# Two layers of attention and mixture of experts: the rows of split maxima are issued by GpSimd instead of SyncE

**Trace summary.** The page is one execution under the profiler, slowest core; times in us unless marked ns, Lnnn a source line. Parts: engine busy times, 40 slices in busy tenths (PEclk is TensorE's granted clock), DMA queues, the critical chain, the costliest instruction groups (busy, mean ns, idle before and its releaser), DMA issues. The chain is left out here.

```text
span 665.3 us, 14737 instructions
## 1 busy us (share of the span) xinstructions
PE 511.0 (77%) x4875; PEld 352.6 (53%) x4875; DVE 427.9 (64%) x1911; ACT 272.4 (41%) x524; POOL 185.5 (28%) x265
## 2 busy tenths in 40 slices
PE   4688998899998666489234499889899854699983
PEld 3243675577776544479212255445455643577763
DVE  8634887688867566723155288568677769888610
ACT  3251365566675222134006117557567450122241
POOL 4347411211110022278702000221111000134473
PEclk9687998899999655679757699789899855589997
DMA  5363223433310321123451402443331040002132
GB/s 162 122 175 108 66 78 122 135 103 104 104 35 2 102 54 48 29 55 38 57 139 61 143 2 84 128 135 104 105 104 34 1 117 12 11 19 27 23 41 21
DMA packets 44007, 50.05 MB, mean 75 GB/s; under 512 B 7665, under 2 KB 34994, under 8 KB 43954
## 3 DMA queue, kind: packets, MB, share of 16 engines
q1 hardware_dynamic: 34066, 32.26, 16.7%
q0 software_dynamic: 9888, 17.11, 11.2%
HBM read 35.25 MB, written 13.70 MB: 74 GB/s over the span
## 5 line engine op out<-in xcount | busy, mean ns | idle before, releaser
L1533 DVE CUSTOM_DVE_ANT_0 xn<-ps,bias 128x256 f32<-128x256 f32 x256 | 95.3, 417 | 29.7 <-issue 28.6
L664 PE MATMUL ps<-qs,ks 75*128 75x256 bf16 x512 | 103.6, 283 | 9.2 <-DMA qs<-m 9.1
L1538 DVE TENSOR_REDUCE mx<-ps 128x2 f32<-128x512 f32 x128 | 83.6, 678 | 41.4 <-PE ps L648 41.2
L648 PE MATMUL ps<-ks,qs 72*128 72x256 bf16 x512 | 102.6, 283 | 7.6 <-DMA qs<-qimg 6.9
L1191 ACT ACTIVATE pbuf<-ps 128x512 f32<-128x512 f32 x128 | 69.5, 595 | 63.6 <-PE ps L668 63.6
L1195 ACT ACTIVATE pbuf<-ps 128x1024 f32<-128x1024 f32 x64 | 65.7, 1026 | 59.6 <-PE ps L664 59.1
L2026 POOL TENSOR_TENSOR on<-oq,rec 128x64 f32<-128x64 f32 (+1 forms) x64 | 18.7, 293 | 244.1 <-DVE rec L1569 244.1
L518 PE MATMUL ps<-bias,identb 128*128 128x512 bf16 x144 | 43.9, 432 | 37.6 <-DMA on<-acc_odd 22.5
L684 PE MATMUL ps<-pbuf,vb 128*32 128x256 f32 x1024 | 71.2, 397 | 1.6 <-DVE mr L1556 1.0
L648 PEld LDWEIGHTS ps<-ks,qs 72*128 72x128 bf16 x512 | 43.0, 100 | 49.4 <-DVE mx L1538 14.2
L664 PEld LDWEIGHTS ps<-qs,ks 75*128 75x128 bf16 x512 | 50.5, 101 | 24.1 <-DMA qs<-m 10.2
(11 more groups left out here) (302 smaller groups left out, 960.7 us busy)
## 6 DMA issues: line engine op xcount, KB each, us to landing
ks<-kimg SPq DMA_DIRECT2D x96, 96.0 KB
w<-in_L_ffn_w POOLq DMA_DIRECT2D x32, 256.0 KB, 4.5
qs<-qimg SPq DMA_DIRECT2D x28, 288.0 KB
kimg<-parts SPq DMA_DIRECT2D x16, 192.0 KB, 2.7
qimg<-parts POOLq DMA_DIRECT2D x8, 192.0 KB, 3.0
qs<-m SPq DMA_DIRECT2D x96, 4.0 KB, 1.7
qimg<-parts SPq DMA_DIRECT2D x8, 192.0 KB, 5.2
qs<-qimg POOLq DMA_DIRECT2D x4, 288.0 KB, 6.7
```

The source lines that it names most:

```text
L648: mm = pe.matmul(o, qs[0:PAIRS, slot // 2, c0 + st * P:c0 + st * P + P], ks[0:PAIRS, slot // 2, c0:c0 + S], start=True, stop=True)
L664: mm = pe.matmul(o, ks[0:ROWS, slot // 2, h * S + tt * P:h * S + tt * P + P], qs[0:ROWS, slot // 2, h * S:h * S + S], start=True, stop=l == 1)
L1533: ins = ve.tensor_tensor_reduce(flat_xn[:, (h % 2 * 2 + st) * S:(h % 2 * 2 + st + 1) * S], ps[:, h % 2, st * S:st * S + S], bias[:, st, :] ...
L1538: ins = ve.tensor_reduce(mx[:, w % 2, 2 * h:2 * h + 2], ps[:, h % 2, :].rearrange("p (a b) -> p a b", a=2), AX.X, ALU.max)
```

**Timings so far.**

| what | value |
|---|---|
| median of 3 runs | 665.69 us (661.71 to 668.43) |
| profiled execution: own time, span | 666.99 us, 665.3 us |
| PE, DVE, ACT, POOL busy | 77%, 64%, 41%, 28% |
| mean granted clock of PE | 0.82 |
| share of the chain that ended last: DMA `qs<-m` | 4% |
| row copies `qs<-m`, SP's queue, x96 | 4.0 KB each, 1.7 us to landing |
| expert weights, POOL's queue, x32 | 256.0 KB each, 4.5 us to landing |

**Task.**

```python
x = x + _L0_xattn_ref(_layernorm(x), ctx_1024, ctx_1024, mask, ...)   # layer 0: bias and mask
x = x + _L0_ffn_ref(_layernorm(x), ...)                               # top-k experts
x = x + _L1_xattn_ref(_layernorm(x), ctx_1024, ctx_1024, ...)         # layer 1: scaled by 1/sqrt(8)
x = x + _L1_ffn_ref(_layernorm(x), ...)                               # balanced assignment

# _L0_xattn_ref
qk = jnp.einsum('bhsd,bhtd->bhst', wq, wk)
attn = jnp.where(mask == 0, -1e9, qk + alibi[None])
attn = jax.nn.softmax(attn, axis=-1)
out = jnp.einsum('bhst,bhtd->bhsd', attn, wv)
```

**Change tried.** The three row copies of every unit leave SP's program and stand in POOL's, each group behind the same wait for `mx_split`: those of units 0 and 1 behind the first two copies of values and ahead of `constants`, those of unit w ahead of normalisation 2w - 4. POOL multiplies one element into a small buffer `idle` ahead of each group. SP keeps the loads of the stacks.

```diff
+        idle = sb("idle", [P, 8])
@@ SP
-            def max_rows(l, slot):
-                par, half = slot // 2, slot % 2
-                cols = slice(half * UH * S, (half + 1) * UH * S)
-                for i in range(PARTS):
-                    sp.dma_start(qs[PAIRS + i:PAIRS + i + 1, par, cols], m3[:, slot % 2, i, :]
-                                 ).then_inc(at[l][f"mrow{slot}"], 16)
             def attention(l):
                 A = at[l]
                 written([range(8), range(8, 16)][l])
-                for w in range(2):
-                    sp.wait_ge(A["mx_split"], w + 1)
-                    max_rows(l, w)
                 with sp.Fori(0, UNITS // 4 - 1) as it:
                     for w in range(4):
                         b = sp.snap(it * 2 + (w // 2 + 2))
                         used = sp.snap(it * 16 + 4 * (w + 1))
-                        split = sp.snap(it * 4 + (w + 3))
                         sp.wait_ge(A["st_ps"], used)
                         load_stack(l, b, w)
-                        sp.wait_ge(A["mx_split"], split)
-                        max_rows(l, (w + 2) % 4)
-                for w in range(UNITS - 2, UNITS):
-                    sp.wait_ge(A["mx_split"], w + 1)
-                    max_rows(l, w % 4)
@@ POOL, attention(l)
                 def batch(it, b, experts=(), more=True):
                     for q in range(4 * b, 4 * b + 4):
+                        if q % 2 == 0 and q // 2 + 2 < UNITS:
+                            max_rows(l, it, q // 2 + 2)
                         normalise(it, q)
                     for e in experts:
                         load_expert(l, it, e)
                     if more:
                         copy(it, b + 2)
                 copy(None, 0)
                 copy(None, 1)
+                max_rows(l, None, 0)
+                max_rows(l, None, 1)
                 if l == 0:
                     constants()
                 batch(None, 0, experts=(0, 6))
                 batch(None, 1, experts=(1, 7))
...
+            def max_rows(l, it, w):
+
+                A, par, half = at[l], w // 2 % 2, w % 2
+                cols = slice(half * UH * S, (half + 1) * UH * S)
+                gp.wait_ge(A["mx_split"], w + 1 if it is None else it * 4 + (w + 1))
+                gp.tensor_tensor(idle[:, 4 * l + w % 4:4 * l + w % 4 + 1], tiny[:], tiny[:], ALU.mult)
+                for i in range(PARTS):
+                    gp.dma_start(qs[PAIRS + i:PAIRS + i + 1, par, cols], m3[:, w % 2, i, :]
+                                 ).then_inc(A[f"mrow{w % 4}"], 16)
```

**Effect.** Slower: a run takes 3.1% more time than it did.

| | before | with the change |
|---|---|---|
| median of 4 runs | 663.70 us (657.72 to 668.43) | 685.96 us (679.14 to 690.55) |
| ratio, 95% interval | | 1.0312 (1.0253 to 1.0371) |
| profiled execution: own time, span | 666.99, 665.3 us | 683.16, 681.5 us |
| POOL busy | 185.5 us | 237.9 us |

A forecast was written before the change was run, and what follows sets the result against it. The prediction took TensorE (PE) to set the pace in layer 0's attention, so its stall counts in full. It summed 665.7 + 7.5 (layer 0) + 1 (layer 1) = 674.2 us and predicted 674 us, range 667 to 682.

The forecast's parts named there:

- The direction: Whole kernel: slower by over 1% at chance 0.67, within 1% at 0.28, faster by over 1% at 0.05.
- the leading mechanism: Layer 0: POOL's wait for unit 1's split delays the constants, these delay unit 2's row copies, PE waits 7.5 us.
- The start of the stall: Layer 0: unit 2's scores were taken to begin at 90.62 us before the change, its split ready at 85.2.
- 18.4 us of constants: POOL, layer 0: the constants, 56.62 to 75.00 us before, would run from about 75.4 to about 93.8.
- The forecast start of unit 2: Layer 0: POOL issues three copies from 93.8 to about 95.8 us; with 2.5 us landing, rows arrive about 98.1.
- The half clock: PE after the pause in layer 0: a drop of its clock could add some more time, no size given.
- +1 us: Layer 1: net loss from earlier stack loads against later row landings.
- 2 to 3 us gained on the stacks: Layer 1: SP, without 1.8 us of row issues per unit, starts some stack loads earlier, saving part of 5.2 us.
- 4 us lost as the rows land later: Layer 1: rows on POOL's queue, behind 256 KB expert loads, lose about 0.7 us in some six units.
- The slower landing: Row copies on POOL's queue: landing takes 2.5 us against 1.7 on SP's.

**Why the prediction was wrong.**

The forecast was 674 us, slower by 8.5, in a range from 667 to 682. Measured were 685.96 us, a ratio of 1.0312 (1.0253 to 1.0371), slower by about 20.7 us. The direction and the leading mechanism were right, the size was not.

**Main cause: right, and mis-sized.** The prediction said that the new wait for unit 1's split holds back the constants in the program of POOL (GpSimd), that these hold back unit 2's rows, and that PE stands still for them: 98.1 - 90.6 = 7.5 us. That is what happened, and it is the main cause of the slower kernel. With the change unit 2's scores began at 98.80 us, and layer 0's scores took 147.4 us instead of 135.4. With the rows of units 0 and 1 alone issued by SP (SyncE) again, they took 136.2 us, and the kernel 669.91 us, a ratio of 1.0053 (0.9994 to 1.0111) to the kernel before. So this term was 11.2 to 12.0 us by the traces, not 7.5. The step that failed is the size of this stall:

- The start of the stall was misread. Unit 2's scores began at 88.96 us before the change; 90.62 us is the second of the unit's four groups, while the wait for the rows stands ahead of the first. This alone makes the term 1.7 us too small.
- "18.4 us of constants" were shifted as a block of unchanged length, and it grew to 20.3 us. Its small bias loads took 7.4 us to land instead of 5.1 and held POOL for 2.34 us. Taking the addition of 4.52 us out of the block moved the row issue only from 94.63 to 94.58 us, so the landing and not the work set its end.
- The forecast start of unit 2, 98.1 us, was still close to the 98.80 measured, in part by luck: the constants began 1.4 us sooner than forecast, as that execution reached unit 0's scores 1.1 us sooner than the one before the change. Counted from unit 0's scores, unit 2's began after 25.9 us instead of 15.0, which is 10.9 us.
- The half clock, named in the prediction and left without a price, came. In the 10.9 us it is about 2.4 us (4.93 us busy at a granted 0.52); behind the pause 5.2 us fully busy at 0.50 lost 2.6 us, of which 1.1 us were left at the end of the layer. 10.9 + 1.1 = 12.0 us.

**Missed: a new collision, which hardly counted.** The shifted addition to `x` on POOL fell on DVE's split of unit 2, and a subtraction took 4.47 us instead of 0.28. PE waited 3.7 us for it, but with the addition moved away PE waited 6.87 us for the rows instead of 4.75 and the kernel took 685.47 us, ratio 1.0321. Two waits in a row were one delay.

**Missed: the end of the program.** The sum ended with layer 1. GpSimd's last drain grew from 3.975 to 7.895 us, because GpSimd had issued 96 DMAs since its drain before instead of 48. An additional drain where GpSimd was idle brought the last one down to 2.671 us. The drain between the layers grew from 12.313 to 13.644 us; with layer 0's rows alone back on SyncE it took 12.508 us. Both were put at nothing, without a reason.

**Layer 1: right terms, wrong sizes.** Expected was +1 us: 2 to 3 us gained on the stacks, 4 us lost as the rows land later. In the profiled execution the stretch became 1.7 us shorter; over the six kernels with layer 1's rows on GpSimd it took 123.2 to 128.6 us, against 126.0 us in both with them on SyncE, so the sign is not shown. PE's wait for the stacks fell from 5.2 to 1.1 us and that for the rows rose from 7.0 to 9.4. The slower landing was inferred from one 4 KB load at 2.5 us; the rows landed in 1.6 us by the median. The Trainium skill, page "DMA: Bandwidth & Descriptors", section "Specifications", gives about 1 us to the first byte for transfers issued by GpSimd and 0.6 for those of SyncE; the whole landings of these rows (1.6 and 1.7 us) do not show such a difference.

**Not settled.** Of the 16.2 us between the two traces, 12.0 (layer 0) + 3.9 (last drain) + 1.3 (drain between the layers) - 1.7 (layer 1) = 15.5 are placed. By the ratio the change costs 20.7 us, 4.5 us more than between these traces, and this is not placed. With layer 1's rows alone on GpSimd the kernel took 676.55 us, ratio 1.0178 (1.0111 to 1.0246), of which the last drain explains 3.9 us and layer 1's scores, 128.6 us instead of 126.0, another 2.6. The kernel with those same rows and 14 groups of layer 0 on GpSimd took less (ratio 1.0053, layer 1's scores in 124.8 us), so the excess does not follow from the rows; no run tells where it comes from.

**What to carry to other kernels.**

When work moves to another engine, write out that engine's program around it and ask what now stands behind each new wait: six DMAs of 4 KB cost 11 to 12 us because a block of 20 us that used to run in the shade stood behind the second group and ahead of the third. Price such a block by what may end it, its own loads too, and add what the clock takes after the pause. Then look at the far end of the program: the last drain of GpSimd cost 0.08 us here for each DMA that it had issued since the drain before, and a drain is cheapest where the engine is idle anyway.

**What the runs showed of the hardware.**

- A drain of GpSimd behind its last DMA took 2.671 us for 32 DMAs since the drain before, 3.975 and 3.978 us for 48, and 7.895 to 7.898 us for 96: 0.082 to 0.083 us each, whether they were 4 KB rows, 256 KB loads or gathers and scatters. A drain behind 64 rows and loads, right behind the last normalisation, took 5.816 us, 0.091 us each. The drain between the layers grew by 1.3 us with 48 more DMAs, 0.03 us each, so the figure does not hold at every place.
- A DVE subtraction with both inputs in SBUF (16x128, 0.28 us) took 4.47 to 4.48 us in three kernels where it began beside a GpSimd addition of 128x2048 in f32 (4.52 us), and ended with it. Before the change DVE's reductions, which read one input from PSUM and one from SBUF, ran beside the same addition at 66.53 to 71.07 us and took 0.42 us each, as elsewhere.
